# Score visits of a fixed shape, one burst of products with V, and half the low halves on GpSimd

### What does this kernel compute?

```python
x = x + attn(layernorm(x))       # qkv = x @ w_qkv + b_qkv; q @ k.T * 8**-0.5,
                                 # causal mask, softmax, @ v, then @ w_proj + b_proj
x_flat = layernorm(x).reshape(-1, d)
probs = sigmoid(x_flat @ Wg + bg)
weights = probs * (probs > 0.5)
h = relu(einsum('td,edh->eth', x_flat, W1) + b1[:, None, :])
expert_out = einsum('eth,ehd->etd', h, W2) + b2[:, None, :]
x = x + einsum('te,etd->td', weights, expert_out)
```

### What was edited?

The score visits are laid down ahead: visit k takes maxima units 2k and 2k+1 and the exponential units that lie 12 earlier, always together, and starts only with banks free for all of them. Before, the scheduler joined whichever pairs were ready, and took one pair alone after a delay. The products with V of a group become one item, in the order of key blocks 0 to 3, in a bank of the ring, which now has seven banks (eight early). Every second slot's low half is made by GpSimd in place of every fourth; such a slot has a second Relu on ScalarE, into `h_all`.

```diff
--- before.py
+++ after.py
@@ -46,12 +46,12 @@
 CHUNK_END = (3, 7, 9)
 UNITS_PER_SEQ = GROUPS * N_U
 
-RING = 6
+RING = 7
 
 EARLY_RING = RING + 1
 PT_SLOTS = 14
 
-POOL_SPLITS = [s for s in range(SLOTS) if s % 4 == 3]
+POOL_SPLITS = [s for s in range(SLOTS) if s % 2 == 1]
 VECTOR_SPLITS = [s for s in range(SLOTS) if s not in POOL_SPLITS]
 
 
@@ -67,8 +67,15 @@
 ENTER = {"full": 190, "mask": 92, "scores": 190, "pv": 98}
 SWITCH_DUE = 0.3
 PV_DUE = 0.3
-HALF_DUE = 2
 AFTER_PE, AFTER_OTHERS, AFTER_DMA = 175, 85, 2000
+
+
+def visits():
+
+    units = [(i, g, u) for i in range(BATCH) for g in range(GROUPS) for u in range(N_U)]
+    return [([("max", *n) for n in units[k:k + 2]],
+             [("ex", *n) for n in units[max(k - EXP_LAG, 0):max(k - EXP_LAG + 2, 0)]])
+            for k in range(0, len(units) + EXP_LAG, 2)]
 
 
 def work_items():
@@ -125,7 +132,7 @@
             put("act", (qk, i), t0 - 14.9 + n, 690, ("pe", (qk, i)),
                 *[("sp", ("stack", i - 1, g)) for g in range(GROUPS)])
             put("dve", (qk + "lo", i), t0 - 14.8 + n, 750, ("act", (qk, i)))
-        put("pe", ("v", i), t0 + 12, 900, ("act", ("xT", i)), ("pe", ("pv", i - 1, GROUPS - 1, 2)))
+        put("pe", ("v", i), t0 + 12, 900, ("act", ("xT", i)), ("pe", ("pv", i - 1, GROUPS - 1)))
         put("dve", ("v", i), t0 + 12.1, 700, ("pe", ("v", i)), ("dve", ("vset", None)))
         put("pool", ("xbp", i), t0 + 22, 1280, ("dve", ("ln1n", i)), ("dve", ("proj", i - 1)))
         for g in range(GROUPS):
@@ -138,7 +145,7 @@
                 put("pe", ("max", i, g, u), at, 0, ("sp", ("stack", i, g)), ("pool", ("mask", None)))
                 put("dve", ("smax", i, g, u), at + .4, 690, ("pe", ("max", i, g, u)))
                 at += PER_UNIT * EXP_LAG
-                freed = ("pv", *ago[2], 0) if u < 4 else ("pv", *ago[1], 1 if u < 8 else 2)
+                freed = ("pv", *ago[2 if u < 4 else 1])
                 put("pe", ("ex", i, g, u), at, 0, ("sp", ("mrow", i, g)), ("pe", freed))
                 put("act", ("exp", i, g, u), at + .3, 600, ("pe", ("ex", i, g, u)),
                     ("pe", ("w1", EXPERTS - 1)))
@@ -155,11 +162,9 @@
                 at = t0 + 8 * g + PER_UNIT * (CHUNK_END[c] + EXP_LAG) + .5
                 put("pool", ("causal", i, g, c), at, (650, 1300, 650)[c],
                     ("act", ("exp", i, g, CHUNK_END[c])), ("act", ("exp", i, g, CHUNK_END[c] - 1)))
-                put("pe", ("pv", i, g, c), at + .5, (916, 916, 458)[c],
-                    ("pool", ("causal", i, g, c)),
-                    ("act", ("og", *ago[1])) if c == 0 else ("pe", ("pv", i, g, c - 1)),
-                    ("dve", ("v", i)))
-            put("act", ("og", i, g), at + .6, 600, ("pe", ("pv", i, g, 2)), ("pe", ("oT", *ago[2])))
+            put("pe", ("pv", i, g), at + .5, 2290, *[("pool", ("causal", i, g, c)) for c in range(3)],
+                ("pe", ("oT", *ago[2])), ("dve", ("v", i)))
+            put("act", ("og", i, g), at + .6, 600, ("pe", ("pv", i, g)), ("pe", ("oT", *ago[2])))
             put("pe", ("oT", i, g), at + 1, 450, ("act", ("og", i, g)))
             put("dve", ("oT", i, g), at + 1.1, 550, ("pe", ("oT", i, g)), ("pe", ("OT", i - 1)))
         put("pe", ("OT", i), at + 1.5, 450, *[("dve", ("oT", i, g)) for g in range(GROUPS)])
@@ -225,6 +230,8 @@
         return "act", ("exp", *item[1:])
     if kind in ("q", "k"):
         return "dve", (kind + "lo", item[1])
+    if kind == "pv":
+        return "act", ("og", *item[1:])
     if kind == "z":
         return ("act", ("hall", *item[1:])) if item[2] in POOL_SPLITS else ("dve", ("hlo", *item[1:]))
     return ("act" if kind in ("nm", "OT", "gate") else "dve"), item
@@ -247,6 +254,7 @@
     banks = EARLY_RING
     emptier = {}
     form = "full"
+    score_visits = visits()
 
     def at(time, what, key):
         events.append((time, what, key))
@@ -271,7 +279,7 @@
             if form != new:
                 cost += ENTER[new]
             form = new
-            if item[0] not in ("y", "pv"):
+            if item[0] != "y":
                 fill(item)
         order[engine].append(item)
         ready[engine].remove(key)
@@ -302,19 +310,14 @@
 
     def pick_pe(now):
         free = holder[:banks].count(None)
-        pairs = {}
         best = pv = None
         for key in ready["pe"]:
             item = key[1]
             due = work[key][0]
             if item[0] in ("max", "ex"):
-                if item[3] % 2 == 0 and due < pairs.get(item[0], (1e9,))[0]:
-                    partner = (item[0], *item[1:3], item[3] + 1)
-                    if ("pe", partner) in ready["pe"]:
-                        pairs[item[0]] = (due, [item, partner])
                 continue
             if item[0] == "pv":
-                if pv is None or due < pv[0]:
+                if free and (pv is None or due < pv[0]):
                     pv = (due, key)
                 continue
             if item[0] != "y" and not free:
@@ -326,23 +329,19 @@
             due += SWITCH_DUE if form != "full" else 0
             if best is None or due < best[0]:
                 best = (due, key)
-        if pv and best and pv[0] + (PV_DUE if form == "full" else 0) < best[0]:
+        if pv and (best is None or pv[0] + (PV_DUE if form == "full" else 0) < best[0]):
             best = pv
-        if not best:
-            best = pv
-        if pairs and free >= 2:
-            due = min(p[0] for p in pairs.values()) + (SWITCH_DUE if form == "full" else 0)
-            if free < 4 or len(pairs) == 1:
-                due += HALF_DUE
-            if best is None or due < best[0]:
-                if pv and form == "full":
-                    start(now, "pe", pv[1])
+        if score_visits:
+            mx, ex = score_visits[0]
+            if free >= len(mx) + len(ex) and all(("pe", unit) in ready["pe"] for unit in (*mx, *ex)):
+                due = min(work[("pe", unit)][0] for unit in (*mx, *ex))
+                due += SWITCH_DUE if form == "full" else 0
+                if best is None or due < best[0]:
+                    if pv and form == "full" and free > len(mx) + len(ex):
+                        start(now, "pe", pv[1])
+                        return
+                    start_scores(now, *score_visits.pop(0))
                     return
-                kinds = sorted(pairs, key=lambda kind: pairs[kind][0])
-                if free < 4:
-                    kinds = kinds[:1]
-                start_scores(now, *[pairs[kind][1] if kind in kinds else [] for kind in ("max", "ex")])
-                return
         if best is not None:
             start(now, "pe", best[1])
 
@@ -459,7 +458,6 @@
         b2_in = g_w[0:EXPERTS, 0:P]
 
         ring = [bank(f"ring{n}") for n in range(RING)]
-        pv_bank = bank("pv_bank")
         y_bank = bank("y_bank")
         ring.append(y_bank)
 
@@ -497,8 +495,6 @@
         s_nm = sem("s_nm")
         s_mrow = [sem(f"s_mrow{g}") for g in range(GROUPS)]
         s_causal = sem("s_causal")
-        s_pv = sem("s_pv")
-        s_og = sem("s_og")
         s_rden = sem("s_rden")
         s_x2n = sem("s_x2n")
         s_x2hi = sem("s_x2hi")
@@ -760,25 +756,21 @@
                     act.wait_ge(*full("ex", i, g, u))
                     b = bank_of("ex", i, g, u)
                     n = i * GROUPS + g
-                    if u == 0:
-                        wait(act, s_pv, 3 * (n - 2) + 1)
-                        slot = 4 * (g % 2)
-                    elif u == 4:
-                        if i == 0 and g == 0:
-                            act.wait_ge(*full("w1", EXPERTS - 1))
-                        wait(act, s_pv, 3 * (n - 1) + 2)
-                    elif u == 8:
-                        wait(act, s_pv, 3 * (n - 1) + 3)
+                    if u == 0 and n >= 2:
+                        act.wait_ge(*full("pv", *divmod(n - 2, GROUPS)))
+                    elif u == 4 and n >= 1:
+                        act.wait_ge(*full("pv", *divmod(n - 1, GROUPS)))
                     slot = 4 * (g % 2) + u if u < 4 else 4 + u
                     sc.activation(pt[:, slot, :], b[:], ACT.Exp, scale=SCALE
                                   ).then_inc(free_sem("ex", i, g, u), 1)
                 elif kind == "og":
                     g = w[2]
                     n = i * GROUPS + g
-                    act.wait_ge(s_pv, 3 * n + 3)
+                    act.wait_ge(*full("pv", i, g))
                     if n >= 2:
                         act.wait_ge(*full("oT", (n - 2) // GROUPS, (n - 2) % GROUPS))
-                    sc.activation(o_grp[:, g % 2, :], pv_bank[:], ACT.Copy).then_inc(s_og, 1)
+                    sc.activation(o_grp[:, g % 2, :], bank_of("pv", i, g)[:],
+                                  ACT.Copy).then_inc(free_sem("pv", i, g), 1)
                 elif kind == "OT":
                     act.wait_ge(*full("OT", i))
                     b = bank_of("OT", i)
@@ -924,7 +916,8 @@
                 elif kind == "v":
```

(26 more changed lines are left out.)

### What does the profiler show before the change?

The page is one execution under the profiler, slowest core; times in us unless marked ns, Lnnn a source line. Parts: engine busy times, 40 slices in busy tenths (PEclk is TensorE's granted clock), DMA queues, the critical chain, the costliest instruction groups (busy, mean ns, idle before and its releaser), DMA issues.

```text
span 750.7 us, 13207 instructions
## 1 busy us (share of the span) xinstructions
PE 714.4 (95%) x4515; PEld 459.5 (61%) x4515; DVE 501.9 (67%) x997; ACT 424.2 (57%) x777; POOL 293.2 (39%) x377
## 2 busy tenths in 40 slices
PE   3779999999999999999999999999999999999996
PEld 2344455667666766667566765667666766667774
DVE  7985658768766677667766777667765776536443
ACT  1444545566655665566566565666656566654442
POOL 5251223345334533344334443344334444344343
PEclk9956869999999999999999999999999999999999
DMA  6701112221131112220132111310131102100310
GB/s 178 200 2 41 30 24 71 78 54 33 23 109 52 45 31 67 80 50 17 38 95 52 39 37 49 89 48 13 29 103 52 38 3 73 30 29 2 98 29 14
DMA packets 28673, 40.23 MB, mean 54 GB/s; under 512 B 3936, under 2 KB 12648, under 8 KB 28608
## 3 DMA queue, kind: packets, MB, share of 16 engines
q1 hardware_dynamic: 28080, 39.20, 19.2%
q10 hardware_dynamic: 528, 0.20, 0.2%
HBM read 23.52 MB, written 2.23 MB: 34 GB/s over the span
## 4 chain that ended last, share of the span: by engine, by line
PE 89%; DVE 5%; issue 3%; POOL 1%; ACT 1%; DMA 0%; POOLq 0%; DVEq 0%
PE ring L1097 12%; PE pv_bank L1173 11%; PE y_bank L1217 9%; PE ring L1038 9%; PE ring L1040 8%; PE ring L1039 8%; PE y_bank L1221 8%; PE y_bank L1219 8%; PE ring L1109 6%; PE ring L1044 4%; PE ring L1159 2%; PE ring L1148 1%; PE ring L1188 1%; PE y_bank L1097 1%; DVE f_buf L1014 1%
## 5 line engine op out<-in xcount | busy, mean ns | idle before, releaser
L805 ACT ACTIVATE h_hi<-ring 128x512 fp32r<-128x512 f32 x256 | 153.4, 599 | 178.9 <-PE ring L1040 152.7
L773 ACT ACTIVATE pt<-ring 128x512 f32<-128x512 f32 x314 | 172.5, 598 | 68.3 <-PE ring L1097 67.4
L1001 DVE SCALAR_TENSOR_TENSOR h_lo<-ring,h_hi 128x512 fp32r<-128x512 f32 x192 | 131.5, 685 | 74.5 <-ACT h_hi L805 72.5
L951 DVE TENSOR_REDUCE negmax<-ring 128x1 f32<-128x512 f32 (+1 forms) x184 | 121.3, 683 | 69.2 <-PE ring L1109 69.1
L699 POOL TENSOR_TENSOR h_lo<-h_all,h_hi 128x512 fp32r<-128x512 f32 x64 | 82.2, 1285 | 161.8 <-ACT h_all L811 148.6
L1097 PE MATMUL ring<-stack 32*128 32x256 f32 (+3 forms) x994 | 120.3, 380 | 12.9 <-ACT pt L773 3.0
L692 POOL TENSOR_SCALAR_AFFINE_SELECT pt<-pt 128x512 f32<-128x512 f32 x128 | 80.1, 639 | 120.6 <-ACT pt L773 120.0
L1097 PEld LDWEIGHTS ring<-stack 32*128 32x128 f32 x994 | 65.5, 193 | 91.2 <-issue 80.5
L1217 PE MATMUL y_bank<-h_hi,w_lo 128*128 128x512 f32 x256 | 114.6, 447 | 3.8 <-POOL h_lo L699 1.6
L1038 PE MATMUL ring<-x2T_lo,w_hi 128*128 128x512 f32 x256 | 109.4, 427 | 0.0
L709 POOL TENSOR_TENSOR f_buf<-f_buf 128x512 f32<-128x512 f32 x56 | 72.3, 1292 | 85.3 <-DVE f_buf L1014 85.2
(11 more groups left out here) (129 smaller groups left out, 760.7 us busy)
## 6 DMA issues: line engine op xcount, KB each, us to landing
f_buf<-gates SPq DMA_DIRECT2D x64, 256.0 KB, 3.3
stack<-parts SPq DMA_DIRECT2D x96, 128.0 KB
x_in<-in_L_attn_x SPq DMA_DIRECT2D x8, 256.0 KB, 2.8
pt<-in_L_ffn_W SPq DMA_DIRECT2D x1, 2048.0 KB, 9.9
out_x<-f_buf SPq DMA_DIRECT2D x8, 256.0 KB, 2.3
stack<-stack SPq DMA_DIRECT2D x32, 16.0 KB
stack<-nmT SPq DMA_DIRECT2D x32, 16.0 KB
wqkv_in<-in_L_attn_w_qkv ACTq DMA_DIRECT2D x1, 192.0 KB, 3.0
```

The costliest lines, as they stand in the source:

```text
L773: sc.activation(pt[:, slot, :], b[:], ACT.Exp, scale=SCALE).then_inc(free_sem("ex", i, g, u), 1)
L805: sc.activation(h_hi[:, (i * SLOTS + s) % 3, :], bank_of("z", i, s)[:], ACT.Relu).then_inc(s_hhi, 1)
L951: v.tensor_reduce(dst, src, AX.X, ALU.max, negate=True).then_inc(free_sem("max", i, g, u), 1)
L1001: v.scalar_tensor_tensor(out=h_lo[:, (i * SLOTS + s) % 3, :], in0=bank_of("z", i, s)[:], scalar=0.0, in1=h_hi[:, (i * SLOTS + s) % 3, :].b ...
```

### How long did it take before?

| | before |
|---|---|
| time, median of 3 runs | 751.51 us (751.17 to 754.06) |
| the profiled execution: its time, and its span | 752.44 us, 750.7 us |
| TensorE busy | 714.4 us (95%), 4515 matmuls |
| VectorE busy | 501.9 us (67%) |
| ScalarE busy | 424.2 us (57%) |
| GpSimd busy | 293.2 us (39%) |
| 40 to 107 us: TensorE busy, granted clock | 60.06 us of 67, 0.66 |
| 107 to 140 us | 31.55 us of 33, 1.00 |
| 140 to 235 us | 94.60 us of 95, 1.00 |
| 235 to 330 us | 95.00 us of 95, 1.00 |
| 705 to 751 us | 37.49 us of 46, 0.97 |
| low halves: VectorE, GpSimd | 192 of 685 ns, 64 of 1285 ns |
| Relu of ScalarE for a GpSimd low half, mean | about 600 ns |
| score visits from 235.0 to 296.4 us | 18: 10 with both kinds, 4 of maxima alone, 4 of exponentials alone |

### What was expected?

TensorE was taken to bound the kernel; 18 us from score visits and 13 us from products with V, against 7 us and 4 us of waits, gave 751.5 - 31 + 11, about 732 us, range 721 to 749.

### Did it help?

| | before | after |
|---|---|---|
| time, median | 751.41 us (751.17 to 754.06, 4 runs) | 725.48 us (724.76 to 725.9, 4 runs) |
| span of the profiled execution | 750.7 us | 724.2 us |
| TensorE busy, idle (span less busy) | 714.4, 36.3 us | 674.6, 49.6 us |
| to the first z of sequence 0 | 120.2 us | 118.4 us |
| from there to the first z of sequence 7 ("the stretch") | 573.3 us | 546.8 us |

What follows compares the result with a forecast made beforehand.

Steps and rivals of the forecast that it cites:

- That TensorE is the bound and that switches between kinds of work are what it can be relieved of: Whole kernel: TensorE busy 714.4 of 750.7 us; the change removes no product, only switches between kinds of work.
- The burst: Products with V: two of three pieces vanish for 32 groups, 0.4 us for each group, 13 us saved.
- The fixed visits: Score visits: about 40 go, 18 us saved; waits cost 7 us from 40 to 107 us and 4 us elsewhere.
- GpSimd's share: 64 more low halves: VectorE 44 us less, ScalarE 38 us and GpSimd 82 us more, all off the path.
- The start: Attention-only stretch, 40 to 107 us: waits for exponentials and four free banks keep the clock low, costing 7 us.
- The way to slower that was named: GpSimd's queue and four banks make each of 166 visits wait 0.25 us: 42 us, near 763 us; slower 0.11.

### Why was the prediction right in sum and wrong in its parts?

The main cause of the 26 us is that the products with V of a group became one burst, in a bank of a ring of seven in place of three pieces in a bank of their own. With that alone the kernel took 736.6 us, against 752.7 us of the kernel before in the same series of runs: 16 us of the 26. It gave as much or more beside the other changes: 19 us where both kernels had the fixed visits (751.2 to 732.5 us), 20 us where both had GpSimd's larger share (749.1 to 729.2). GpSimd's larger share on top of the burst gave 7 to 8 us more (729.2), and the fixed visits on top of both 2 to 4 us (725.5), which the intervals do not tell from nothing. "The stretch" below is the part from the first z of sequence 0 to the first z of sequence 7, 573.3 us before and 546.8 us after. A "half visit" is an uninterrupted run of scores that holds only maxima or only exponentials, and a "departure" is each time that TensorE leaves the full matmuls of z, y and their like for scores or products with V.

**That TensorE is the bound and that switches between kinds of work are what it can be relieved of: right in the stretch.** In the trace of after the scores and the products with V have about as many matmuls and take 19 us less there; a full matmul costs 0.23 us, and about 0.18 us more are lost beside each departure from full matmuls. With each joined visit put out as two, the order and the banks kept, the kernel took 799.4 us, 74 us more: 0.54 us for each extra visit. Ahead of the stretch it does not hold: there the change takes TensorE's busy time from 96.0 to 81.2 us, and the first z starts only 1.7 us sooner.

**The burst, forecast at 13 us: right, a little small.** It measured 16 us alone. In the stretch 27 bursts take 6.9 us less than 80 pieces, and z and y take 7.4 us less, for which 38 departures fewer account with 6.8 us. The forecast had counted one gap of 0.09 us for a departure; the full matmul behind it is late by as much again. In these figures of the stretch up to 3.4 us may be chance, as the profiled execution of the kernel before lost as much to two falls of the clock and the one with the burst had none.

**The fixed visits, forecast at 18 us less 11 us of waits, 7 us in all: the waits were sized too small.** The saving in TensorE's time was right: taking the fixed visits out of the full change raised its busy time by 18.8 us. But its idle time fell by 17.3 us, not 11, so that the kernel took 729.2 in place of 725.5 us. With the fixed visits as the only change it took 751.2 us, no faster than the kernel before (752.7): TensorE was busy for 13.3 us less and idle for 15.0 us more. The forecast was of 40 visits fewer, and it is 56 against the kernel before, 46 against the one with everything but the fixed visits. Of these 46, 31 lie before the first z, and there 12.8 of the 18.8 us are saved and 15.3 of the 17.3 us lost again. A half visit costs TensorE time, but there it is time that TensorE would otherwise, in large part, have spent waiting. For what it would wait, banks or operands, was not separated.

**GpSimd's share, forecast at nothing: this is the step that failed.** No engine that it relieves bounds the kernel, yet it is worth 3.6 us alone, 7 us on the burst and 7 us on the burst with fixed visits (732.5 against 725.5). With the fixed visits it brings TensorE's idle time in the stretch from 8.0 to 3.3 us and z and y from 357.3 to 354.8 us. Without them it goes with more joined pairs: 10 half visits fewer, scores 3.9 us less. "Off the path" was read from busy shares, and these did not show it. Whether the gain is the relief itself, or the other order that the scheduler makes of it (10 departures fewer with the fixed visits), was not separated.

**The start, forecast 7 us longer, with a clock kept low: wrong.** TensorE's idle time up to the first z grew from 24.1 to 37.3 us, as forecast in kind, but the first z came 1.7 us sooner, not 7 later, and the granted clock from 40 to 107 us was 0.69 against 0.66. Against the kernel with everything but the fixed visits, which reached the first z at 115.9 us, the fixed visits cost 2.5 us there.

So 732 us was close to 725.5 us in part by luck. Part by part, the fixed visits with their waits were forecast 3 to 5 us too good, the burst 3 us too poor and GpSimd's share 7 us too poor; the first offsets some of the rest. The way to slower that was named, waits at each fixed visit that eat their gain, is what happened to the fixed visits by themselves; it could not sink the whole because most of the gain did not come from them.

Open: the burst and the seventh bank in the ring came together in every run, so what each gives is not known. The 6.9 us of the products with V can only be the burst's; a burst in a bank of its own beside a ring of six was not run. Nor was the kernel with the fixed visits and GpSimd's share but the products in three pieces.

### What carries over to other kernels?

When one engine is full, divide its busy time into work and the price of changing between kinds of work: gather the pieces of one kind that wait for the same thing, as here the products with V. Be wary of a rule that always joins two kinds of work: it makes each wait for the later of the two and for twice the banks, so read idle time beside busy time before crediting it, and stage by stage: busy time saved where the engine waits anyway is worth nothing. A busy share of 60% does not prove that relieving a helper engine is worth nothing; here it was worth 7 us.

### What did the runs show of the hardware?

- The first full matmul behind a run of scores or of products with V is followed after 0.32 to 0.34 us in place of 0.23, and the last one ahead of it after 0.32 us, in every kernel here.
- A visit whose maxima and exponentials lie on the same rows of the array took 0.76 us, one on different rows with as many matmuls 0.59 us. The kernel after has 25 such visits in the stretch and before had 13, an estimated 12 x 0.17 = 2 us; with the burst and pairs joined as they are ready there are 37 to 39.
- In the kernel before, waits of 0.73 and 0.72 us at 367 and 453 us were each followed, about 1.8 us after their end, by a fall to half the clock that cost 1.7 us, more than the wait. Waits as long (0.76 to 0.81 us, five in the stretch with the fixed visits alone) were followed by none, so what made the clock fall is not shown. The Trainium skill, page "TensorE: Matmul & The Clock Gate", section "What's actually happening", says that the clock gate goes by how busy TensorE has been lately; the two falls behind idle time fit that, and the five waits show that one such wait is not enough by itself.
